# Second attention product with the probabilities stationary, and a reordered first layer norm

**Profiler page.** The page is one execution under the profiler, slowest core; times in us unless marked ns, Lnnn a source line. Parts: engine busy times, 40 slices in busy tenths (PEclk is TensorE's granted clock), DMA queues, the critical chain, the costliest instruction groups (busy, mean ns, idle before and its releaser), DMA issues.

```text
span 2111.0 us, 29359 instructions; the slowest of 8 cores (2081.2 to 2111.0 us)
## 1 busy us (share of the span) xinstructions
PE 1915.8 (91%) x8756; PEld 829.2 (39%) x8756; DVE 1282.0 (61%) x1637; ACT 1505.6 (71%) x1904; POOL 30.2 (1%) x38
## 2 busy tenths in 40 slices
PE   3799899999999998999779999999999999989995
PEld 1334334444333443444334434444333335434442
DVE  4656887787776443544555686666776764244545
ACT  3389789899999755655435977789999996454543
POOL 1000000000000000000000000000000000000000
PEclk9899999999999999999899988889999998999998
DMA  8210011011003301132521000000000070001122
GB/s 212 52 20 11 1 21 41 21 41 41 21 1 73 68 30 41 60 100 91 130 90 31 11 1 11 1 11 11 1 11 1 1 140 21 1 21 60 41 80 100
DMA packets 21748, 90.67 MB, mean 43 GB/s; under 512 B 2656, under 2 KB 2912, under 8 KB 20064
## 3 DMA queue, kind: packets, MB, share of 16 engines
q1 hardware_dynamic: 17280, 65.07, 9.3%
q0 software_dynamic: 4320, 23.73, 7.0%
HBM read 95.73 MB, written 16.78 MB: 53 GB/s over the span
## 4 chain that ended last, share of the span: by engine, by line
PE 72%; DVE 11%; ACT 7%; issue 6%; DMA 2%; DVEq 0%; ACTq 0%; SPq 0%
PE ps_s L538 21%; PE ps_pv L555 20%; PE ps_w L522 8%; PE ps_w L620 7%; PE ps_w L605 6%; PE ps_w L508 4%; ACT pt L731 3%; PE ps_s L660 3%; PE ps_w L632 2%; PE ps_w L572 1%; DMA lx<-x 1%; DVE yt L1048 1%; DVE stg L906 1%; DVE stg L904 1%; DMA ut<-x 1%
## 5 line engine op out<-in xcount | busy, mean ns | idle before, releaser
L731 ACT ACTIVATE pt<-ps_s 128x1024 bf16<-128x1024 f32 x1024 | 1020.1, 1025 | 184.2 <-PE ps_s L538 171.4
L555 PE MATMUL ps_pv<-pt,V 128*128 128x512 bf16 x2048 | 630.8, 388 | 25.6 <-DVE stg L904 18.7
L538 PE MATMUL ps_s<-qe,ke 128*128 128x512 bf16 x2048 | 626.6, 388 | 19.3 <-ACT pt L731 11.1
L912 DVE RECIPROCAL rec<-stg 64x256 f32<-64x256 f32 x256 | 423.5, 1707 | 2.1
L522 PE MATMUL ps_w<-xn,wqk 128*128 128x512 bf16 x1024 | 325.3, 388 | 12.5 <-DVE V L882 10.5
L555 PEld LDWEIGHTS ps_pv<-pt,V 128*128 128x128 bf16 x2048 | 202.8, 99 | 295.5 <-issue 91.0
L538 PEld LDWEIGHTS ps_s<-qe,ke 128*128 128x128 bf16 x2048 | 184.9, 99 | 313.3 <-issue 184.5
L770 ACT ACTIVATE h<-ps_w,sm 128x512 bf16<-128x512 f32 x144 | 98.7, 687 | 174.1 <-PE ps_w L620 96.7
L605 PE MATMUL ps_w<-xn,w1t 128*128 128x512 bf16 x768 | 181.6, 379 | 12.9 <-ACT ub L755 8.5
L508 PE MATMUL ps_w<-wvt,xn 128*128 128x512 bf16 x512 | 149.5, 400 | 12.3 <-DVE V L882 12.3
L522 PEld LDWEIGHTS ps_w<-xn,wqk 128*128 128x128 bf16 x1024 | 101.8, 100 | 142.0 <-issue 37.3
(11 more groups left out here) (129 smaller groups left out, 1418.1 us busy)
## 6 DMA issues: line engine op xcount, KB each, us to landing
ut<-x SPq DMA_DIRECT2D x32, 512.0 KB, 4.1
xt<-x SPq DMA_DIRECT2D x32, 512.0 KB, 4.1
out<-yt SPq DMA_DIRECT2D x32, 512.0 KB, 3.3
lx<-x SPq DMA_DIRECT2D x16, 512.0 KB, 7.8
wqk<-wqk POOLq DMA_DIRECT2D x16, 512.0 KB, 6.5
wvt<-wv POOLq DMA_DIRECT2D x4, 1024.0 KB, 11.3
w1t<-cnw POOLq DMA_DIRECT2D x2, 2048.0 KB, 20.9
gw<-gcw SPq DMA_DIRECT2D x2, 2048.0 KB, 22.5
```

The lines of the kernel that those rows point to most:

```text
L538: mm = pe.matmul(ps_s[blk % 2][:, m * 512:(m + 1) * 512], ke[j % 2][hh][:, blk * 128:(blk + 1) * 128], qe[j % 2][hh][:, q0:q0 + 512], star ...
L555: mm = pe.matmul(ps_pv[m][:], V[j // 4][:, at_v:at_v + 128], pt[(n - 1) % 3][:, m * 512:(m + 1) * 512], start=(blk == 0), stop=(blk == TB ...
L731: act.activation(pt[(n - 1) % 3][:], ps_s[blk % 2][:], AF.Exp, bias=-8.0, scale=0.125).then_inc(sem["exp_done"], 1)
L912: v.reciprocal(rec[lo:lo + 64, r * 256:(r + 1) * 256], stg[hi:hi + 64, r * 256:(r + 1) * 256]).then_inc(sem["rcp_done"], 1)
```

**Starting point.**

| what | before |
|---|---|
| time, median of 3 runs (lowest to highest) | 2122.13 us (2093.47 to 2198.35) |
| the profiled execution: time / span | 2112.63 us / 2111.0 us |
| spans of the cores | 2081.2 to 2111.0 us |
| mean granted TensorE clock of the cores | 0.959 to 0.976 of full |
| busy: TensorE / ScalarE / VectorE | 1915.8 (91%) / 1505.6 (71%) / 1282.0 us (61%) |
| chain that ended last: TensorE / VectorE / ScalarE / issue / DMA | 72% / 11% / 7% / 6% / 2% |

**Task.**

```python
xn = layernorm(x)                                  # [16, 2048, 1024]
q, k, v = (xn @ w.T, split into 16 heads of 64)
q_embed = softplus(q) * (cos(f), sin(f))           # 128 numbers per head
k_embed = softplus(k) * (cos(f + bias), sin(f + bias))
attn = softmax(q_embed @ k_embed.T / 8)
a = (attn @ v, heads side by side) @ wo.T
gf = global_net(mean of xn over tokens)            # 1024 -> 512 -> 256 -> 1
out = xn
for _ in range(3):
    tf = coupling_net(out)                         # 1024 -> 1024 -> 512 -> 256 -> 1
    out = out + (0.1 + ar * (0.7 * gf + 0.3 * tf - 0.5) * 2) * twist(out)
return x + a + out
```

**Patch.** The second product takes 128 queries by 128 keys of the probabilities as the stationary side and 64 columns of V with a one behind them as the moving side. Its result has the queries on partitions, and the sum of the probabilities in column 64. VectorE takes reciprocals of 4 sums at a time and multiplies straight from PSUM into a staging tile `att`; when both heads of a pair are in it, TensorE turns it by 8 transposes and VectorE copies them to `ai`. Steps `rcp` and `nmul` fall away, and `otr` (the turn) comes in, placed before projections of the next pair. A `rope` that falls at the end or start of a group of 16 blocks is held, and the K tables of the next pair are made some blocks earlier. The score product waits for the halves of the queries separately.

In the first sequence, statistics run three tiles ahead where they ran two ahead, the value copies of the first half go from VectorE to ScalarE, and projections of Q and K are spread among the tiles. The loads of weights wait: `wv` for the first token tile, the first `wqk` for the first normalized tile, the second for the fourteenth, the small ones for the last. The second sequence projects Q before K, with its K tables behind the first two units.

```diff
+VD = D + 2
+VW = NP * VD
...
         if i % 16 == 15:
             o.add("evac", *key[:4])
-            for r in range(4):
-                later.append((now + 2 + 2 * r, ("rcp",) + key[:4] + (r,)))
-            later.append((now + 10, ("nmul",) + key[:4]))
+            if key[2]:
+                turns.append((s, j, key[3]))
...
+        def turn():
+            o.add("otr", *turns.pop(0), bank=o.wbank())
+
+        def turn_then_put(st):
+
+            if turns and st[0] in ("qk", "v") and st[-1] == 0:
+                turn()
+            put(st)
...
-                for r, i in enumerate((11, 13, 14, 28)):
+                for r, i in enumerate((9, 10, 11, 27)):
...
+                if j == NP - 1 and i % 16 == 6 and turns:
+                    turn()
...
+                    if fills[pos][0] == "rope" and i % 16 in (14, 15, 0):
+                        held.append(fills[pos])
+                    else:
+                        turn_then_put(fills[pos])
                     pos += 1
...
             o.add("stat", 0, 0)
+            lnorm(0, 0)
             o.add("stat", 0, 1)
-            lnorm(0, 0)
-            units = [(w, ch) for ch in range(NCH) for w in (1, 0)]
-            late = []
+            o.add("stat", 0, 2)
+            values, late = list(range(TB)), []
...
-                if t + 2 < TB:
-                    o.add("stat", 0, t + 2)
...
+                if t + 3 < TB:
+                    o.add("stat", 0, t + 3)
+                for r in {8: (0, 1), 9: (2,), 10: (3,)}.get(t, ()):
+                    o.add("ktab", s, 0, r)
+
+                if t in (4, 5, 8, 9, 12):
+                    for st in qk_unit(s, 0, 1 - t % 4, t // 4 - 1):
+                        if st[0] == "rope":
+                            late.append(st)
+                        else:
+                            put(st)
+                if t % 4 > 1 or t < 4 or t == 13:
+                    value_unit(t)
+                if t in (5, 9, 10, 14):
+                    value_unit(t)
+                if t in (11, 14):
+                    o.add(*late.pop())
+            for w, ch in ((1, 3), (0, 2), (0, 3)):
+                for st in qk_unit(s, 0, w, ch):
+                    put(st)
+                value_unit(TB)
+            while value_unit(TB):
+                pass
...
             o.add("ld_tabs", s)
-            for r in range(4):
-                o.add("ktab", s, 0, r)
             late = []
             for u in range(8):
-                for st in qk_unit(s, 0, 1 - u // 4, u % 4):
+                for st in qk_unit(s, 0, u // 4, u % 4):
...
+                if 2 <= u < 6:
+                    o.add("ktab", s, 0, u - 2)
...
-                    mm = pe.matmul(ps_pv[m][:], V[j // 4][:, at_v:at_v + 128], pt[(n - 1) % 3][:, m * 512:(m + 1) * 512],
-                                   start=(blk == 0), stop=(blk == TB - 1))
-                                   start=(blk == 0), stop=(blk == TB - 1))
+
+                    for t in range(4):
+                        mm = pe.matmul(ps_pv[m][:, t * (D + 1):(t + 1) * (D + 1)], pt[(n - 1) % 3][:, (4 * m + t) * 128:(4 * m + t + 1) * 128],
+                                       V[j // 4][:, at_v:at_v + D + 1], start=(blk == 0 and t == 0), stop=(blk == TB - 1), skip_group_check=True)
...
+            elif kind == "otr":
+                s, j, sq = key
+                bank, n = at(kind, *key)
+                _, use = at("pvstart", s, j, 1, sq)
+                pe.wait_ge(sem["pv0_free"], use)
+                pe.wait_ge(sem["pv1_free"], use + pv1_off[s])
+                free(bank, n)
+                dst = pw(bank).bitcast(BF16)
+                for t in range(SQC // 128):
+                    mm = pe.transpose(dst[:, t * 128:(t + 1) * 128], att[sq][:, t * 128:(t + 1) * 128], ident[:])
+                mm.then_inc(sem[f"{bank}_full"], 1)
...
+            elif kind == "vev" and key[1] == 0:
+                s, half, tb = key
+                bank, n = at("v", s, half, tb, 0)
+                act.wait_ge(sem[f"{bank}_full"], n)
+                dst = V[0][:, tb * VW:(tb + 1) * VW].rearrange("p (h d) -> p h d", d=VD)[:, :, 0:D]
+                act.copy(dst, pw(bank)[:].rearrange("p (h d) -> p h d", d=D)).then_inc(sem[f"{bank}_free"], 1)
...
-                if n > 1:
-                    v.wait_ge(sem["nmul_done"], 2 * (n - 1))
-                v.wait_ge(sem["pv0_full"], use)
-                v.tensor_copy(stg[:, 0:512], ps_pv[0][:]).then_inc(sem["pv0_free"], 1)
-                v.wait_ge(sem["pv1_full"], use + pv1_off[s])
-                v.tensor_copy(stg[:, 512:1024], ps_pv[1][:]).then_inc(sem["pv1_free"], 1)
...
+                use = (use, use + pv1_off[s])
                 for m in range(2):
+                    v.wait_ge(sem[f"pv{m}_full"], use[m])
+                    v.reciprocal(rec[n % 2][:, 4 * m:4 * m + 4], ps_pv[m][:, D:4 * (D + 1):D + 1]).then_inc(sem["rcp_done"], 1)
+                if hh == 0 and (s, j) != (0, 0):
+
+                    b, k = at("otr", *((s, j - 1) if j else (s - 1, NP - 1)), sq)
+                    v.wait_ge(sem[f"{b}_full"], k)
+                for m in range(2):
+                    v.wait_ge(sem["rcp_done"], 2 * n - 1 + m)
+                    r_ = rec[n % 2][:, 4 * m:4 * m + 4].unsqueeze(2).broadcast_to([128, 4, D])
+                    dst = att[sq][:, m * 512:(m + 1) * 512].rearrange("p (t c) -> p t c", t=4)[:, :, hh * D:(hh + 1) * D]
+                    src = ps_pv[m][:, 0:4 * (D + 1)].rearrange("p (t d) -> p t d", t=4)[:, :, 0:D]
+                    v.tensor_mul(dst, src, r_).then_inc(sem[f"pv{m}_free"], 1)
+            elif kind == "otr":
+                s, j, sq = key
+                bank, n = at(kind, *key)
+                v.wait_ge(sem[f"{bank}_full"], n)
+                v.tensor_copy(ai[j][:, sq * SQC:(sq + 1) * SQC], pw(bank).bitcast(BF16)[:]).then_inc(sem[f"{bank}_free"], 1)
...
+                else:
+                    pool.wait_ge(sem["l0_ld"], 16)
                 pool.dma_start(wvt[:], wv_d[half]).then_inc(sem["wv_ld"], 16)
...
+                else:
+                    pool.wait_ge(sem["lnorm_done"], 14 if j else 1)
                 pool.dma_start(wqk[j % 2][:], wqk_d[j]).then_inc(sem[f"wqk_ld{j % 2}"], 16)
...
             elif kind == "ld_small":
+                pool.wait_ge(sem["lnorm_done"], TB)
```

More of the change, by code:

```diff
@@ L77, in put, with pv @@
         o.add(*st, bank=o.wbank() if first else None)
-    def pv(s, n, later, now):
+    def pv(s, n, turns):
         j, i = n // 64, n % 64
@@ L87, in pv @@
             o.add("evac", *key[:4])
-            for r in range(4):
-                later.append((now + 2 + 2 * r, ("rcp",) + key[:4] + (r,)))
-            later.append((now + 10, ("nmul",) + key[:4]))
+            if key[2]:
+                turns.append((s, j, key[3]))
     def attention(s):
-        later = []
+        turns = []
+        def turn():
[4 more added lines that the diff above has]
+            put(st)
         for j in range(NP):
@@ L136, in attention @@
             mm = [k for k, st in enumerate(fills) if st[0] in ("qk", "v")]
-            total, given, pos = len(mm), 0, 0
+            total, given, pos, held = len(mm), 0, 0, []
             for i in range(64):
@@ L145, in attention @@
                         ahead += 1
-                    put(fills[pos])
+                    turn_then_put(fills[pos])
                     pos += 1
                 if n >= 2:
-                    pv(s, n - 2, later, n)
+                    pv(s, n - 2, turns)
                 for st in side.get(i, ()):
@@ L164, in attention @@
                         given += 1
-                    put(fills[pos])
+                    if fills[pos][0] == "rope" and i % 16 in (14, 15, 0):
+                        held.append(fills[pos])
+                    else:
+                        turn_then_put(fills[pos])
                     pos += 1
-            while pos < len(fills):
-                put(fills[pos])
-                pos += 1
+                while held and i % 16 not in (14, 15, 0):
+                    put(held.pop(0))
+            for st in held + fills[pos:]:
+                put(st)
         for n in (NP * 64 - 2, NP * 64 - 1):
-            pv(s, n, later, NP * 64)
-        for _, st in later:
-            o.add(*st)
+            pv(s, n, turns)
     def lnorm(s, tb):
@@ L189, in order_of_work, with value_unit @@
             o.add("stat", 0, 0)
+            lnorm(0, 0)
             o.add("stat", 0, 1)
-            lnorm(0, 0)
-            units = [(w, ch) for ch in range(NCH) for w in (1, 0)]
-            late = []
+            o.add("stat", 0, 2)
+            values, late = list(range(TB)), []
+            def value_unit(t):
+                if values and values[0] < t:
+                    for st in v_unit(s, 0, values.pop(0)):
+                        put(st)
+                    return True
             for t in range(TB):
@@ L196, in order_of_work @@
                     o.add("ldx0", t + 6, bank=f"l{t % 6}")
-                if t == 6:
```

(66 more changed lines are left out.)

**Outcome.** Faster: a run takes 6.2% less time than it did.

The changed kernel took 1963.61 us, median of 5 runs, lowest 1961.3; in the same runs the kernel before took 2122.13 us, lowest 2093.05. The ratio is 0.9376 with a 95% interval of 0.9353 to 0.9398, a gain of 6.2%. The profiled execution took 1961.3 us, its cores spanned 1949.7 to 1959.7 us, with granted TensorE clocks of 0.980 to 0.983.

The account below looks back on a forecast made before the run. In attention TensorE was taken as the later of two nearly balanced engines, with ScalarE setting the pace after the change. 2112 us less 60 (attention), 25 (start) and 3 (K tables) gave about 2025 us, range 1975 to 2080.

Parts of the forecast that it names:

- A load and 65-column pair at 30 ns, a block at 0.24 us: Second attention product: a block takes 0.24 us where it took 0.43, about 190 us less TensorE work.
- ScalarE sets the pace, and half of its 117 us of idle time, 60 us, can be won: Attention: with TensorE relieved, only ScalarE's idle time, about 117 us over 1024 blocks, can be won; half counted, 60 us.
- VectorE is not the limit: Attention: dropping the reciprocals (117.3 us of VectorE in 340) only makes it answer sooner when accumulators must come free.
- 12 us from gating the weight loads: Kernel start: first token tile lands after 20.79 us in company with weight loads; gating those saves about 12 us.
- 13 us from statistics three ahead and value copies on ScalarE: Layer norm: statistics three tiles ahead and value copies on ScalarE take perhaps 13 us more out.
- 3 us from the late K tables: K tables made late: saves 3 us.
- The base: Whole kernel: the time before the change, 2112 us, from which the predicted savings were subtracted.
- The strongest way to the other side: Attention: 52 ns pairs win nothing, lower TensorE clock in a tenth of blocks loses 60 us: about 2145; slower-by-over-2% chance 0.04.

**Why the prediction was right in direction and mechanism, and too small.**

The main cause of the measured gain, from about 2093 to 1962 us, is the TensorE time of the second attention product. It fell from 0.43 to 0.24 us per block of 128 keys by 1024 queries, and with it attention fell by 46 and 42 us in the two sequences, two thirds of the gain. Putting TensorE time back into the changed kernel, by issuing the same matmuls a second time, took the gain away in step: 0.12 us per block more cost 22 us a sequence and 0.24 us more cost 55; on a straight line between them the old 0.43 us would cost 41 of the 44 us won.

The prediction was 2025 us, 1975 to 2080. The measured 1963.6 us lies below that range; the measured ratio on its own base of 2112 us would have given 1981, inside it.

- **A load and 65-column pair at 30 ns, a block at 0.24 us: right.** The timeline has eight pairs in 0.24 us and, with the matmuls doubled, sixteen in 0.48. At the pace of the 512-column matmuls (0.43 us for two) 65 columns alone are 27 ns, so of the weight load hardly anything shows: it hides behind the columns of the pair before. The 25 ns that the prediction gave a pair with one column are the distance of starts, eight pairs from 779.79 to 779.99 us; less the tail of 0.16 its 0.34 us would make 22. The Trainium skill, page "TensorE: Matmul & The Clock Gate", section "Back-to-back issue gap", gives an isolated spacing of N / 2.4 + 2.5 ns; by that an estimate for 65 columns is 29.6 ns, and this trace agrees with its 30. The sustained figure in the same section of the Trainium skill, 81 ns at 128 columns, is not met here: eight 128-column transposes with their own loads started about 56 ns apart, and the measurement decides.
- **ScalarE sets the pace, and half of its 117 us of idle time, 60 us, can be won: right in kind, mis-sized.** Attention won 88. The idle time of ScalarE ahead of the exponentials, core 5 and its whole span, before and then after:

```profile
L731 ACT ACTIVATE pt<-ps_s 128x1024 bf16<-128x1024 f32 x1024 | 1018.0, 1025 | 167.5 <-PE ps_s L538 153.6 <-PE ps_pv L555 2.3
...
L773 ACT ACTIVATE pt<-ps_s 128x1024 bf16<-128x1024 f32 x1024 | 1001.7, 1024 | 69.0 <-PE ps_s L557 54.3 <-PE ps_pv L576 2.2 <-issue 0.3
```

  It fell by 98.5 us. The prediction scaled a calm middle stretch to 117 us, where the whole span of this core has 167.5, and then took half of it with no row to say half. The halving was the weaker step: from 300 to 600 us the idle time went from 28.8 us for 247 exponentials to 9.3 for 269, from 117 to 35 ns each, and over 1024 blocks that alone is an estimated 84 us. "Sets the pace" was also too sharp. With 61 us of TensorE work put back per sequence (half of the second product issued twice) 22 us came through, though the two engines were then busy alike, 286.6 and 285.0 of 300 us: they hand over to each other in every block, and each waits for the other.
- **VectorE is not the limit: right.** With the long reciprocals of the kernel before turned into copies, 364 us less for VectorE, the ratio to the kernel before was 0.9958 (0.9896 to 1.0019). That run kept VectorE's copies out of the accumulators; TensorE's waits for VectorE there fell from 28.8 to 10.7 us with the change, and how much of these 18 us came through is not shown.
- **12 us from gating the weight loads: the size was near, the reading wrong.** With the waits of the weight loads taken out of the changed kernel, attention began 8.8 us later. But the DMA of 20.79 us at the head of the chain, which the prediction took for the first tile's load, was not that: the first tile's statistics started at 6.6 us before the change too. This DMA ended at 23.69 us, just ahead of the third tile's statistics at 23.85. The second tile, whose load ran beside the weights, started at 19.2 us before and at 10.1 after.
- **13 us from statistics three ahead and value copies on ScalarE: too low.** All that lies ahead of the first attention won 32.1 us, so with 9 for the waits about 23 are left for its new order. The trace before repeats a tile every 3.85 us, with a wait of 0.93 us for ScalarE's scale factor and the value copy of 0.68 us in VectorE's row; the trace after repeats every 2.35 us in its steady part. Which of these moves, or of the Q and K projections spread among the tiles, won how much was not tried.
- **3 us from the late K tables: the worst of the terms.** The stretch between the two attentions fell by 17.1 us on core 5 and by 13.5 on the mean of the cores. The timeline of the kernel before, core 5, in the second sequence's first projections (start us, us, instruction, idle before and its releaser), VectorE and then TensorE:

```profile
1087.12 0.75 DVE L841 TENSOR_SCALAR TcK<-Ts,msinb 128x2048 bf16<-128x2048 bf16 x1 [7.86 <-DMA Ts<-sinc]
1087.79 0.75 DVE L843 TENSOR_SCALAR TsK<-Tc,sinb 128x2048 bf16<-128x2048 bf16 x1
1088.45 2.35 DVE L846 SCALAR_TENSOR_TENSOR TcK<-Tc,cosb,TcK 128x2048 bf16<-128x2048 bf16 x1
1090.71 2.35 DVE L849 SCALAR_TENSOR_TENSOR TsK<-Ts,cosb,TsK 128x2048 bf16<-128x2048 bf16 x1
1092.97 0.68 DVE L882 CAST V<-ps_w 128x512 bf16<-128x512 f32 x1
...
1093.80 3.57 PE L508 MATMUL ps_w<-wvt,xn 128*128 128x512 bf16 x8 [10.32 <-DVE V L882]
```

  The K tables waited for their load and took 6 us, and the copy that frees TensorE's bank stood behind them in VectorE's order. TensorE idled 10.3 us. Its next eight matmuls took 3.57 us, 0.43 us each where they took 0.215 before: it was granted a clock of 0.50 from 1093.8 to 1097.4 us, the lower of its two levels, after 1.00 from 1060 to 1083 us. The prediction looked at the cost of the operations alone, not at this chain of waits by order. In the changed kernel, core 5, the same place reads (ScalarE, then VectorE):

```profile
1001.25 0.59 ACT L744 CAST V<-ps_w 128x512 bf16<-128x512 f32 x1 [0.29 <-PE ps_w L525]
...
1004.68 0.75 DVE L883 TENSOR_SCALAR TcK<-Ts,msinb 128x2048 bf16<-128x2048 bf16 x1 [6.02 <-DMA Ts<-sinc]
```

  The tables still wait for their load, but the copy no longer stands behind them, and TensorE runs on. The value copies of the first half thus went to ScalarE in the second sequence too, not in the first alone as the account of the change has it. So the tables' new place, the copies' new engine and Q ahead of K all bear on this stretch. With the steps ahead of attention put back in both sequences it took 388.7 us again; which of the three won how much was not tried.
- **The base.** The sum started from 2112 us, a profiled execution with a granted clock of 0.96 on its slowest cores; the lowest times were 2093. This alone shifted the forecast of 2025 us by 19, and the terms that were too small make up the rest: attention 60 against 88, the start 25 against 32, the K tables 3 against 17, with 4 us lost behind the second attention (core 5).
- **The strongest way to the other side**, pairs at load plus columns (52 ns) and TensorE at its lower clock in a tenth of the blocks, 2145 us in all, did not come: a pair took 30 ns, and the mean granted clock rose, from 0.973 to 0.983 on core 5.

**What to carry to other kernels.**

When two engines take turns in every block, price the relief of the later one by its dose: issue the suspected work a second time and see how much of it comes through. A product with few moving columns pays if its weight load hides behind them; here 65 columns and a 128x128 load cost 30 ns, and the sums come out as a column, which takes the long reciprocals along. Look for bank-freeing copies that stand in one engine's order behind work that waits for a load: here 6 us of tables, themselves behind a load, held TensorE for 10 us, and its next eight matmuls ran at half the clock.

**What the runs showed that was not expected.**

A reciprocal of 64x256 elements took 1.71 us and a copy of the same elements 0.28 us; taking away that difference 256 times in the kernel before, 364 us of VectorE, left the time where it was as far as the interval tells (ratio 0.9896 to 1.0019). And TensorE work added to the changed kernel came through in part though the score product still idled 10.5 us in a 300 us stretch: on core 5 36% of the first 61 us a sequence and 53% of the next 61, on the mean of the cores about a third and then over a half.
